# A fused cross-attention, self-attention and feed-forward kernel: context subtractions and down-weight casts in the drain of the self-attention

## The chip, the cores and the metric

The kernel runs on one core of a Trainium2 chip. The metric is the device time of one execution in microseconds, the median of the runs shown. TensorE multiplies, VectorE, ScalarE and GpSimd do the work between the products, SyncE issues the transfers. The engines run each its own program and meet at semaphores.

## The reference

`x` has 64 sequences of 32 tokens with 256 features, 2048 tokens in all. Three sublayers follow each other, each added to its input:

```
x = x + xattn(layernorm(x), ctx)     # 16 heads, 257 context rows for each sequence
x = x + attn(layernorm(x))           # 32 query heads, 8 key heads, causal over 32 tokens
x = x + ffn(layernorm(x))            # the last sublayer

# ffn: 256 -> 1024 -> 256
gated = silu(x @ w_gate.T) * (x @ w_up.T)
out   = gated @ w_down.T
# attn, for each head: softmax(q k / 8) v, then the heads' outputs @ o_w.T
```

Everything is in 32-bit floats.

## The kernel before

**Numbers in two parts.** The products of the self-attention's projections and of the feed-forward layer are made of three passes in a rounded 32-bit format (`product`, L802): each operand is split into a high part (a rounding cast) and a low part (operand minus high part), and high by high, high by low and low by high are added. So every operand of such a product costs a cast on one engine and a subtraction on another. For the context of the attention the cast is ScalarE's (`ctxH`, L749) and the subtraction VectorE's (`ctxL`, L1313). Both read the context where TensorE left it, in the bank AVS. For the down weights of the feed-forward layer, 128x2048 numbers that were loaded into `rD` long before, the cast is L776 on ScalarE (`WD[:, 0]`) and the subtraction L1364 on VectorE (`WD[:, 1]`, which lies over `rD`).

**The self-attention** goes over 8 tiles of 256 tokens (`u`, NF = 8), each in 8 steps (`r`). A step is written once for each engine in a function `s_step(u, r, cur, prev, par)`. It is a software pipeline: what a step projects has its scores made two steps later, its weights transposed three steps later (TensorE L1018), spread into a block-diagonal form by ScalarE (`spread_weights`, L737), multiplied with the values four steps later (TensorE L1029, into AVS, then L749), and its context multiplied with the output weights five steps later (L1054, the three passes of L806 to L808). `alive(r, lag, cur, prev)` says whether the work of that lag exists in this step. `sctx_evac` counts the casts L749, `sctx_lo` the subtractions L1313, `bd_act` the spreads, `sweights_ready` GpSimd's last softmax multiplication (L585).

**The drain** of the self-attention is `s_step(NF, r, False, True, 0)` for r = 0 to 4: nothing new is projected, what is on its way is finished. It is mixed with the start of the feed-forward stage by `f_tiles` (L386), whose order is the same on all engines: drain 0, drain 1, feed-forward step 0 of tile 0, drain 2, feed-forward step 1, drain 3, drain 4, feed-forward steps 2 to 7, and then the other tiles.

In a drain step, in program order:

- TensorE: scores (r < 2), transposes of the weights (r < 3), the context product L1029 (r < 4; it waits for the spread of the step before and for the subtraction of the step before, since it overwrites AVS), in step 0 the last layernorm transposes L818, and the output product (it waits for the low part of the context of the step before).
- ScalarE: spread (even steps ahead of the exponential, odd steps behind the cast), exponential (r < 2), the cast L749 (r < 4), in step 1 the cast of the down weights L776, in step 0 the evacuation of two layernorm transposes (L631).
- VectorE: in step 4 the residual L1307, the subtraction L1313 of the context that the step before cast, mask (L1325), maximum (L1331), sum (L1347) and reciprocal (L1351) of the softmax (r < 2), in step 2 the subtraction of the down weights L1364, in step 0 the low parts of the layernorm L1141 (two), in step 4 the residual L1373.
- GpSimd: shift by the maximum (L578) and multiplication with the reciprocal (L585) (r < 2).

**A feed-forward step** (`f_step(t, j, ...)`, 8 for each tile of 256 tokens) multiplies gate and up weights (12 products of 256 columns, as the output product has 12), ScalarE takes the SiLU of the gate (L794; the first one is preceded by the load of its table), VectorE multiplies by up (L1405), GpSimd casts the hidden numbers (L613), VectorE subtracts (L1411), and two steps later TensorE multiplies by the down weights. Between them VectorE carries pieces of the next layernorm (`norm`, L1115 to L1134). The first down product, in feed-forward step 2, waits for `wd_lo`.

Of the kernel before, what the change touches and what calls it, by code (L numbers as in the profile page):

```python
# [8 lines left out]
ALU = mybir.AluOpType  # L9
# [53 lines left out]
def perceiver(nc, a, out):  # L63
    ctx = ExitStack()
    with ctx:
# [176 lines left out]
        AVS = ps[:, 5, :]  # L242
# [243 lines left out]
        def _(pool):  # L486
# [70 lines left out]
            def s_step(u, r, cur, prev, par):  # L557
                n = 8 * u + r
                w, g = r // 2, r % 2

                def add():

                    if r == 0 and not prev:
                        pool.wait_ge(op_done, NT)
                    pool.wait_ge(srope_mul, n + 1)
                    a1, a2 = (x[g][:, 0:4 * P].rearrange("p (c t s) -> p c t s", c=2, s=32) for x in (r1, r2))
                    if g == 0:
                        nc.gpsimd.tensor_tensor(rk[:, w % 2], r1[0][:, 4 * P:], r2[0][:, 4 * P:],
                                                ALU.add).then_inc(skeys_added, 1)
                    nc.gpsimd.tensor_tensor(rq[:, w % 2, g].rearrange("p (t c s) -> p c t s", c=2, s=32), a1, a2,  # L570
                                            ALU.add).then_inc(srope_added, 1)

                i = r % 2
                scores = sm[:, i].rearrange("p (g t) -> p g t", g=8)
                if alive(r, 2, cur, prev):

                    pool.wait_ge(smax_ready, n - 1)
                    nc.gpsimd.tensor_tensor(scores, scores, smax[:, i].unsqueeze(2).to_broadcast([P, 8, 32]),  # L578
                                            ALU.subtract).then_inc(sshifted, 1)
                if cur and g:  # L580
                    add()
                if alive(r, 2, cur, prev):

                    pool.wait_ge(srcp_ready, n - 1)
                    nc.gpsimd.tensor_tensor(scores, scores, srcp[:, i].unsqueeze(2).to_broadcast([P, 8, 32]),  # L585
                                            ALU.mult).then_inc(sweights_ready, 1)
                if cur and not g:
                    add()
                if r == 3 and cur and not is_tile(u, NF - 1):
                    split_lo(u + 1, 1 - par)  # L590
                if cur and not prev and r in (2, 4, 5):
                    if r == 2:
                        pool.wait_ge(ld_o, 16)
                    for k in {2: (0,), 4: (1,), 5: (2, 3)}[r]:
                        four = slice(4 * k, 4 * k + 4)
                        nc.gpsimd.tensor_copy(WOH[0][:, four], WOS[:, four]).then_inc(wo_hi, 1)
                if is_tile(u, NF - 1) and g:

                    pool.wait_ge(wf_hi, w + 1)
                    nc.gpsimd.tensor_tensor(GL[w // 2][:, w % 2], rF[w // 2][:, w % 2], GH[w], ALU.subtract).then_inc(wf_lo, 1)  # L600
# [17 lines left out]
        def _(act):  # L618
# [91 lines left out]
            def s_step(u, r, cur, prev, par):  # L710
# [55 lines left out]
                if is_tile(u, NF - 1) and not g:  # L766
# [3 lines left out]
                    if r == 4:  # L770
                        act.wait_ge(sqk_done, 8 * u + 4)
                    nc.scalar.copy(GH[w], rF[w // 2][:, w % 2]).then_inc(wf_hi, 1)
                if not cur and r == 1:

                    act.wait_ge(ld_d, 16)
                    nc.scalar.copy(WD[:, 0], rD).then_inc(wd_hi, 1)  # L776
                if not cur and r == 0:

                    for k in range(2):
# [21 lines left out]
        def _(pe):  # L801
# [267 lines left out]
            def f_step(t, j, cur, prev, after, odd):  # L1069
# [18 lines left out]
                if (j >= 2 and cur) or (j < 2 and prev):  # L1088

                    jm = (j + 6) % 8  # L1090
                    pe.wait_ge(hidden_ready, n - 1)
                    if j == 2 and not prev:
                        pe.wait_ge(wd_lo, 1)
                    for s in range(2):
                        last = product(DN(odd == (j >= 2))[:, s], [(hT[:, j % 2, 0, s * P:(s + 1) * P], hT[:, j % 2, 1, s * P:(s + 1) * P])],
                                       [(WD[:, 0, jm], WD[:, 1, jm])], first=jm == 0, last=jm == HC - 1)
                    last.then_inc(down_done, 1)
# [8 lines left out]
        def _(dve):  # L1106
# [173 lines left out]
            def s_step(u, r, cur, prev, par):  # L1280
# [22 lines left out]
                if prev and r in (4, 5):  # L1303
# [1 line left out]
                    dve.wait_ge(sproj_done, 8 * u + r - 4)  # L1305
                    xt = xres[:, bass.ds(2 * u - 6 + r, 1)].rearrange("p o d -> p (o d)")
                    nc.vector.tensor_tensor(xt, xt, OPS[r - 4], ALU.add).then_inc(sresid_done, 1)  # L1307
                if alive(r, 5, cur, prev):

                    if r == 5 and not prev:  # L1310
                        dve.wait_ge(u_lo, 2)
                    dve.wait_ge(sctx_evac, n - 4)
                    nc.vector.tensor_tensor(ctxL[1 - g].rearrange("p k t -> p (k t)"), AVS,  # L1313
                                            ctxH[:, 1 - g].rearrange("p k t -> p (k t)"), ALU.subtract).then_inc(sctx_lo, 1)
# [41 lines left out]
                if cur and not prev and r >= 4:  # L1356
# [1 line left out]
                    dve.wait_ge(wo_hi, r - 3)  # L1358
                    four = slice(4 * r - 16, 4 * r - 12)
                    nc.vector.tensor_tensor(WOH[1][:, four], WOS[:, four], WOH[0][:, four], ALU.subtract).then_inc(wo_lo, 1)  # L1360
                if not cur and r == 2:

                    dve.wait_ge(wd_hi, 1)
                    nc.vector.tensor_tensor(WD[:, 1], rD, WD[:, 0], ALU.subtract).then_inc(wd_lo, 1)  # L1364
                if not cur and r == 0:

                    for k in range(2):
# [148 lines left out]
```

## Time and profile before

| what | value |
|---|---|
| median of 3 runs | 1203.85 us (1203.25 to 1203.86) |
| profiled execution, its own time | 1203.85 us |
| its span, first to last instruction | 1202.1 us |
| TensorE busy | 1152.7 us (96%) |
| VectorE busy | 890.6 us (74%) |
| GpSimd busy | 623.5 us (52%) |
| ScalarE busy | 587.0 us (49%) |
| mean granted clock of TensorE | 0.988 |

The lines of a view in order of time give start and length in microseconds, the engine, the line of the kernel, the operation, output and input, and in brackets how long the engine sat idle before and what ended that. Groups of like instructions stand as one line with a count. TensorE's instructions are pipelined, so a product starts 0.12 us after the one before though each is shown with 0.28 us. "Issue" is a wait for nothing that the profile shows. The granted clock is a share of 2.4 GHz: 1.00 is 2.4 GHz, 0.50 is 1.2 GHz.

### The profile page before, as it was taken

Reading aid. Unit: us, or ns where it says so; the run is one execution under the profiler, and the core shown is the slowest. Engines: PE = TensorE matmul, PEld = TensorE weight load, DVE = VectorE, ACT = ScalarE, POOL = GpSimd, SP = SyncE. Lnnn points to the kernel's source line nnn. Section 1 sums busy time; section 2 is a strip of 40 time slices with the busy share of each in tenths; the row PEclk is TensorE's granted clock in tenths of the full one; section 3 lists DMA queues with packets and bytes.
Section 4 is the critical chain, followed back from the end, with each engine's and each line's share of the span. In section 5 each row is a group of like instructions: output and inputs, shape, how many; then the busy total and the mean of one; then the engine's idle time right before and its main releaser. Section 6 shows DMA issues by size and latency. Waiting matters only on the chain. (4 is left out here: it accounts for less than half of the span.)

```text
span 1202.1 us, 31291 instructions
## 1 busy us (share of the span) xinstructions
PE 1152.7 (96%) x10592; PEld 968.5 (81%) x10592; DVE 890.6 (74%) x1996; ACT 587.0 (49%) x1785; POOL 623.5 (52%) x764
## 2 busy tenths in 40 slices
PE   7999999999999999999998799999999999789998
PEld 6868878888787887888876688878878888689998
DVE  5466878778787787877875897778777788556774
ACT  3444444444444444444454566666766667612221
POOL 0277656566565665656664665545554546312221
PEclk9999999999999999999998999999999999899999
DMA  9512111121111111121121300000000000000000
GB/s 346 190 54 72 54 55 52 54 70 53 54 53 58 66 53 54 53 63 60 53 68 39 140 2 1 1 2 2 1 2 1 2 1 1 1 2 18 17 17 19
DMA packets 26535, 57.23 MB, mean 48 GB/s; under 512 B 3136, under 2 KB 7616, under 8 KB 24768
## 3 DMA queue, kind: packets, MB, share of 16 engines
q1 hardware_dynamic: 26432, 55.96, 14.3%
q8 instruction: 51, 0.84, 0.3%
q14 instruction: 52, 0.43, 0.1%
HBM read 53.86 MB, written 2.10 MB: 47 GB/s over the span
## 5 line engine op out<-in xcount | busy, mean ns | idle before, releaser
L806 PE MATMUL ps<-rounded 128*128 128x256 f32 (+1 forms) x992 | 292.9, 295 | 6.3 <-issue 2.9
L807 PE MATMUL ps<-rounded 128*128 128x256 f32 (+1 forms) x992 | 283.1, 285 | 0.0
L808 PE MATMUL ps<-rounded 128*128 128x256 f32 (+1 forms) x992 | 283.0, 285 | 0.0
L513 POOL TENSOR_TENSOR words<-words 128x384 f32<-128x384 f32 x128 | 132.1, 1032 | 219.6 <-DVE words L1232 218.9
L647 ACT ACTIVATE words<-ps,words 128x257 f32<-128x257 f32 x256 | 119.5, 472 | 212.3 <-DVE words L1215 212.3
L868 PEld LDWEIGHTS ps<-words 128*128 128x128 f32 x1536 | 182.5, 192 | 42.6 <-issue 32.9
L806 PEld LDWEIGHTS ps<-rounded 128*128 128x128 f32 x992 | 187.6, 189 | 34.8 <-issue 31.1
L868 PE MATMUL ps<-words 128*128 (+1 forms) x1536 | 209.1, 284 | 0.0
L808 PEld LDWEIGHTS ps<-rounded 128*128 128x128 f32 x992 | 188.1, 190 | 1.5
L807 PEld LDWEIGHTS ps<-rounded 128*128 128x128 f32 x992 | 188.0, 189 | 1.4
L737 ACT COPY words<-ps 32x256 f32<-32x256 f32 x256 | 93.0, 363 | 59.2 <-PE ps L1018 56.9
L1227 DVE TENSOR_TENSOR words<-ps,words 128x384 f32<-128x384 f32 x128 | 70.9, 554 | 57.3 <-PE ps L868 56.2
L655 ACT COPY words<-ps 128x512 f32<-128x512 f32 x128 | 75.2, 587 | 73.6 <-PE ps L890 70.8
L613 POOL CAST rounded<-words 128x256 fp32r<-128x256 f32 x64 | 30.5, 477 | 127.2 <-DVE words L1405 127.2
L570 POOL TENSOR_TENSOR words<-words 128x512 f32<-128x512 f32 x64 | 82.4, 1288 | 25.6 <-DVE words L1339 25.6
L837 PE MATMUL ps<-words 64*128 64x257 f32 x512 | 91.4, 434 | 3.7 <-ACT words L640 2.6
L1215 DVE TENSOR_REDUCE words<-ps 128x2 f32<-128x514 f32 x128 | 87.6, 684 | 1.2 <-PE ps L837 1.2
L849 PE MATMUL ps<-words 128*64 128x128 f32 x1024 | 85.0, 285 | 1.4 <-POOL words L513 0.3
L578 POOL TENSOR_TENSOR words<-words 128x256 f32<-128x256 f32 x64 | 39.5, 617 | 86.6 <-DVE words L1331 84.9
L1319 DVE TENSOR_TENSOR words<-ps,words 128x768 f32<-128x768 f32 x64 | 52.5, 821 | 41.4 <-PE ps L808 41.4
L494 POOL TENSOR_TENSOR words<-words 128x512 f32<-128x512 f32 x64 | 81.6, 1275 | 0.0
L1029 PE MATMUL ps<-words 128*64 128x256 f32 x512 | 70.7, 397 | 10.0 <-DVE rounded L1313 10.0
(110 smaller groups left out, 2323.3 us busy)
## 6 DMA issues: line engine op xcount, KB each, us to landing
words<-in_kvT SPq DMA_DIRECT2D x64, 257.0 KB, 2.7
words<-in_kvn SPq DMA_DIRECT2D x64, 256.0 KB, 2.9
words<-in_pairs SPq DMA_DIRECT2D x8, 1024.0 KB, 7.0
words<-in_x SPq DMA_DIRECT2D x2, 1024.0 KB, 9.5
words<-in_qS SPq DMA_DIRECT2D x1, 2048.0 KB, 9.5
words<-in_gu SPq DMA_DIRECT2D x2, 1024.0 KB, 9.2
words<-in_oS SPq DMA_DIRECT2D x1, 2048.0 KB, 7.8
out<-words SPq DMA_DIRECT2D x8, 256.0 KB, 2.1
```

The lines of the kernel that those rows point to most:

```text
L494: nc.gpsimd.tensor_tensor(nraw[:, i], nraw[:, i], NCOS, ALU.mult).then_inc(rows_mul, 1)
L513: nc.gpsimd.tensor_tensor(m1[:, i], m1[:, i], m2[:, i], ALU.add).then_inc(rope_added, 1)
L570: nc.gpsimd.tensor_tensor(rq[:, w % 2, g].rearrange("p (t c s) -> p c t s", c=2, s=32), a1, a2, ALU.add).then_inc(srope_added, 1)
L647: nc.scalar.activation(at[:, i, e], SC(t, p)[:, e], ACT.Exp, bias=nmax[:, i, e:e + 1], accum_out=rsum[:, i, e:e + 1]).then_inc(exp_done, 1)
L737: last = nc.scalar.copy(dst, TRS[32 * b:32 * b + 32].rearrange("p (k c s) -> p k c s", k=4, c=2))
L806: nc.tensor.matmul(o, wh, xh, start=first and j == 0, stop=False)
L807: nc.tensor.matmul(o, wh, xl, start=False, stop=False)
L808: ins = nc.tensor.matmul(o, wl, xh, start=False, stop=last and j == n - 1)
L837: last = nc.tensor.matmul(SC(t, p)[:, e], xq[rows, par, p % 2, p // 2], KT[rows, p // 2], start=True, stop=True)
L849: last = nc.tensor.matmul(QT[64 * e:64 * e + 64, 0:P], SM[:, (p + 7) % 8, c, 64 * e:64 * e + 64], m1[:, 1 - i, c * P:(c + 1) * P], start=c ...
L868: last = nc.tensor.matmul(QB(i)[:, cols], A[:, kc, p, cols], hnT[:, kc, tok], start=kc == 0, stop=kc == KD - 1)
L1215: nc.vector.reduce_max(nmax[:, i], SC(t, p), AX.X, negate=True).then_inc(mx_ready, 1)
```

## The change

In the drain, VectorE subtracts a context at the end of the step in which ScalarE casts it (steps 0 to 3) instead of at the start of the next. The subtraction at the start of step 0, for the context of the last regular step, stays; those at the start of steps 1 to 4 are gone. The down weights are cast by GpSimd in two halves of 128x1024, at the end of steps 0 and 1, instead of by ScalarE at once in step 1; the wait for their load goes with the first half. VectorE subtracts them in two halves, at the end of steps 2 and 3 behind the context's subtraction, instead of at once in step 2. The first down product waits for both halves. The regular steps of the loops are the same.

```diff
--- before.py
+++ after.py
@@ -594,6 +594,12 @@
                     for k in {2: (0,), 4: (1,), 5: (2, 3)}[r]:
                         four = slice(4 * k, 4 * k + 4)
                         nc.gpsimd.tensor_copy(WOH[0][:, four], WOS[:, four]).then_inc(wo_hi, 1)
+                if not cur and r < 2:
+
+                    if r == 0:
+                        pool.wait_ge(ld_d, 16)
+                    rows = slice(4 * r, 4 * r + 4)
+                    nc.gpsimd.tensor_copy(WD[:, 0, rows], rD[:, rows]).then_inc(wd_hi, 1)
                 if is_tile(u, NF - 1) and g:
 
                     pool.wait_ge(wf_hi, w + 1)
@@ -770,10 +776,6 @@
                     if r == 4:
                         act.wait_ge(sqk_done, 8 * u + 4)
                     nc.scalar.copy(GH[w], rF[w // 2][:, w % 2]).then_inc(wf_hi, 1)
-                if not cur and r == 1:
-
-                    act.wait_ge(ld_d, 16)
-                    nc.scalar.copy(WD[:, 0], rD).then_inc(wd_hi, 1)
                 if not cur and r == 0:
 
                     for k in range(2):
@@ -1090,7 +1092,7 @@
                     jm = (j + 6) % 8
                     pe.wait_ge(hidden_ready, n - 1)
                     if j == 2 and not prev:
-                        pe.wait_ge(wd_lo, 1)
+                        pe.wait_ge(wd_lo, 2)
                     for s in range(2):
                         last = product(DN(odd == (j >= 2))[:, s], [(hT[:, j % 2, 0, s * P:(s + 1) * P], hT[:, j % 2, 1, s * P:(s + 1) * P])],
                                        [(WD[:, 0, jm], WD[:, 1, jm])], first=jm == 0, last=jm == HC - 1)
@@ -1305,7 +1307,7 @@
                     dve.wait_ge(sproj_done, 8 * u + r - 4)
                     xt = xres[:, bass.ds(2 * u - 6 + r, 1)].rearrange("p o d -> p (o d)")
                     nc.vector.tensor_tensor(xt, xt, OPS[r - 4], ALU.add).then_inc(sresid_done, 1)
-                if alive(r, 5, cur, prev):
+                if alive(r, 5, cur, prev) and (cur or not r):
 
                     if r == 5 and not prev:
                         dve.wait_ge(u_lo, 2)
@@ -1358,10 +1360,16 @@
                     dve.wait_ge(wo_hi, r - 3)
                     four = slice(4 * r - 16, 4 * r - 12)
                     nc.vector.tensor_tensor(WOH[1][:, four], WOS[:, four], WOH[0][:, four], ALU.subtract).then_inc(wo_lo, 1)
-                if not cur and r == 2:
-
-                    dve.wait_ge(wd_hi, 1)
-                    nc.vector.tensor_tensor(WD[:, 1], rD, WD[:, 0], ALU.subtract).then_inc(wd_lo, 1)
+                if not cur and r < 4:
+
+                    dve.wait_ge(sctx_evac, n - 3)
+                    nc.vector.tensor_tensor(ctxL[g].rearrange("p k t -> p (k t)"), AVS,
+                                            ctxH[:, g].rearrange("p k t -> p (k t)"), ALU.subtract).then_inc(sctx_lo, 1)
+                if not cur and r in (2, 3):
+
+                    dve.wait_ge(wd_hi, r - 1)
+                    rows = slice(4 * r - 8, 4 * r - 4)
+                    nc.vector.tensor_tensor(WD[:, 1, rows], rD[:, rows], WD[:, 0, rows], ALU.subtract).then_inc(wd_lo, 1)
                 if not cur and r == 0:
 
                     for k in range(2):
```

## Rows read from the trace of the kernel before

**Rows 1.** The page's head: the span

```profile
span 1202.1 us, 31291 instructions
```

**Rows 2.** Waits of TensorE, 1028 to 1061 us: total, times, longest

```profile
PE ps L1029 <- DVE rounded L1313: 9.0, 3, 5.4
```

**Rows 3.** Stretches: length, each engine's busy us, TensorE's granted clock, DMA share, GB/s

```profile
1046.00:1050.60 4.60, 4.60 (x20) 3.52 (x21) 2.03 (x1) 0.59 (x1) 0.00 (x0) 0.50 0.00 0
...
1052.20:1055.30 3.10, 0.06 (x3) 0.06 (x3) 2.14 (x7) 0.38 (x1) 0.56 (x1) 1.00 0.00 0
...
1059.10:1190.00 130.90, 130.90 (x1105) 130.75 (x1106) 88.05 (x299) 28.02 (x73) 27.85 (x58) 1.00 0.04 15
```

**Rows 4.** TensorE in time, 1036 to 1060: start, length, line, idle before

```profile
1036.18 1.08 PE L1029 MATMUL ps<-words 128*64 128x256 f32 x8 [0.47 <-DVE rounded L1313]
1037.20 0.38 PE L806 MATMUL ps<-rounded 128*128 128x256 f32 x1
...
1040.15 0.38 PE L1018 MATMUL ps<-words 128*128 128x128 f32 x2
1045.98 1.98 PE L1029 MATMUL ps<-words 128*64 128x256 f32 x8 [5.45 <-DVE rounded L1313]
...
1055.27 1.08 PE L1029 MATMUL ps<-words 128*64 128x256 f32 x8 [3.04 <-DVE rounded L1313]
1056.28 0.39 PE L806 MATMUL ps<-rounded 128*128 128x256 f32 x1
...
1059.10 0.38 PE L806 MATMUL ps<-rounded 128*128 128x256 f32 x1 [1.11 <-DVE rounded L1313]
```

**Rows 5.** ScalarE in order of time, 1038 to 1057 us

```profile
1038.35 1.48 ACT L737 COPY words<-ps 32x256 f32<-32x256 f32 x4
1039.85 1.90 ACT L776 CAST rounded<-words 128x2048 fp32r<-128x2048 f32 x1
1041.77 1.28 ACT L794 ACT_TABLE_LOAD   x1
...
1043.35 1.47 ACT L737 COPY words<-ps 32x256 f32<-32x256 f32 x4
...
1056.39 0.59 ACT L749 CAST rounded<-ps 128x512 fp32r<-128x512 f32 x1 [3.74 <-PE ps L1029]
```

**Rows 6.** VectorE in order of time, 1034 to 1055 us

```profile
1034.68 0.76 DVE L1141 TENSOR_TENSOR rounded<-ps,rounded 128x256 fp32r<-128x256 f32 x2 [0.23 <-ACT rounded L631]
1035.36 0.68 DVE L1313 TENSOR_TENSOR rounded<-ps,rounded 128x512 fp32r<-128x512 f32 x1
...
1043.48 0.42 DVE L1405 TENSOR_TENSOR words<-ps,words 128x256 f32<-128x256 f32 x1 [4.82 <-ACT words L794]
...
1045.15 0.68 DVE L1313 TENSOR_TENSOR rounded<-ps,rounded 128x512 fp32r<-128x512 f32 x1
...
1052.68 0.42 DVE L1405 TENSOR_TENSOR words<-ps,words 128x256 f32<-128x256 f32 x1 [4.65 <-ACT words L794]
...
1054.44 0.68 DVE L1313 TENSOR_TENSOR rounded<-ps,rounded 128x512 fp32r<-128x512 f32 x1
```

**Rows 7.** GpSimd in order of time, 1036 to 1045 us

```profile
1036.90 0.62 POOL L578 TENSOR_TENSOR words<-words 128x256 f32<-128x256 f32 x1 [1.75 <-DVE words L1331]
...
1044.08 0.40 POOL L613 CAST rounded<-words 128x256 fp32r<-128x256 f32 x1 [4.72 <-DVE words L1405]
```

**Rows 8.** Lines L596 and L1360 (ns, first and last start); VectorE at 676 us

```profile
L596 POOL CAST rounded<-words x4: 1032/1036/1041, 675.8 to 695.0; 128x1024 fp32r<-128x1024 f32 x4
...
L1360 DVE TENSOR_TENSOR rounded<-words,rounded x4: 1225/1363/1846, 685.2 to 704.3; 128x1024 fp32r<-128x1024 f32 x4
...
675.75 0.41 DVE L1325 SCALAR_TENSOR_TENSOR words<-ps,words 128x256 f32<-128x256 f32 x1
676.08 0.72 DVE L1129 SCALAR_TENSOR_TENSOR words<-words 128x1 f32<-128x1 f32 x1
```

**Rows 9.** A stretch of slow clock between the two attentions

```profile
640.00:645.00 5.00, 3.69 (x20) 2.52 (x21) 4.05 (x10) 1.79 (x7) 1.74 (x3) 0.61 0.00 0
```

## The prediction

> **What bounds the kernel now.** I read, in this order, the time and span, the waits of TensorE, TensorE's work by stretches, and then the drain on each engine in order of time. The span is 1202.1 us [rows 1] and the profiled run took 1203.85 us, which is also the median of the three runs (1203.25 to 1203.86), so 1.75 us lie around the span and a microsecond of span is a microsecond of the time. In the feed-forward stage TensorE is busy in 130.90 of 130.90 us at the full clock [rows 3]: what starts that stage earlier ends the kernel earlier by as much. Just ahead of it, from 1028 to 1061 us, TensorE waits 9.0 us in three waits, all in front of the context product (L1029) and all ended by VectorE's subtraction of the context (L1313) [rows 2]. The single waits stand in order of time [rows 4]: 0.47 us at 1036.18, 5.45 us at 1045.98, 3.04 us at 1055.27, and 1.11 us at 1059.10 in front of the last output product. After the 5.45 us the clock is at 0.50 for 4.60 us of work [rows 3], which at the full clock would take 2.30 us. So 10.07 us of waits and 2.30 us of slow clock, 12.4 us, are all that can be had here.
>
> I call the steps of the drain 0 to 4, their context products AV(0) to AV(3), the evacuation and rounding of a context on ScalarE (L749) cast(r), and its subtraction on VectorE sub(r). The two feed-forward steps that lie between them are F0 (after step 1) and F1 (after step 2).
>
> Why the waits are there: VectorE subtracts a context only at the start of the next step. Sub(1) stands behind F0's hidden product (L1405), and that waits for ScalarE: spread(1) (L737) to 1039.83, the cast of the down weights 1039.85 to 1041.75, the table load at 1041.77, and the SiLU [rows 5]. VectorE gets to L1405 at 1043.48 and to sub(1) at 1045.15 [rows 6]. AV(2) overwrites the bank that sub(1) reads, so it starts only at 1045.98. Sub(2) stands behind F1's hidden product in the same way, and that one needs a gate product that TensorE can issue only after AV(2).
>
> **Part 1: sub(r) in the step of its cast.** Neither work nor count changes: five subtractions of 0.68 us before and after. One is where it was, at the start of step 0; four move.
>
> Step 0. VectorE idles 0.23 us before its two subtractions at L1141 (1034.68), and sub(0) follows at 1035.36 [rows 6]. Sub(0) now goes first and fills that idle time, so AV(1) loses its 0.47 us and starts at 1035.71. The mask that follows on VectorE starts about 0.2 us earlier, and with it the softmax chain to spread(1), which ends at 1039.83 - 0.20 = 1039.63. What sub(0) is put ahead of is L1141 (0.76 us for two); F0's gate product needs them only after 1036.7, when they are long done.
>
> Step 1. AV(1) takes 1.02 us (1036.18 to 1037.20), the 24 products behind it 2.95 us (1037.20 to 1040.15) [rows 4]: TensorE is free at 1035.71 + 1.02 + 2.95 = 1039.68. The transposes of step 2 need spread(1): 1039.63 and a hop of 0.15 (sub ends 1055.12, AV starts 1055.27 [rows 4, 6]) make 1039.78; with 0.38 us for them AV(2) comes at 1040.16. Sub(1) is out of the way: cast(1) ran ahead of spread(1) at 1038.35, and the reciprocal in front of sub(1) is older than GpSimd's last softmax multiplication, which ended at 1044.08 - 4.72 = 1039.36 and took 0.62 as its twin does [rows 7]; so sub(1) is done by 38.74 + 0.68 = 1039.42. AV(2) gains 5.82 us, and with no such gap in front of it the clock stays up.
>
> **Part 2: the down weights leave ScalarE.** The table load waits for no more than spread(1) (1039.63) and the end of the first gate product (about 1039.80): I take 1039.80 in place of 1041.77, of which 1.90 us is the removed cast [rows 5]. VectorE's hidden product follows the load by 1.71 us (1041.77 to 1043.48), spread(2) by 1.58 us (to 1043.35) [rows 5, 6]: 1041.51 and 1041.38. Spread(2) ends 1.47 us later, 1042.85, cast(2) of 0.59 us [rows 5] at 1043.44. AV(2) was over at 1041.24 and doesn't hold it.
>
> VectorE is through F0 at 1041.51 + 1.67 (1043.48 to 1045.15) = 1043.18 and now waits for cast(2). This is the wait that the change adds; behind it stand half a weight subtraction and F1's hidden product. Sub(2) runs from 1043.48 to 1044.16, AV(3) starts 0.15 us later, at 1044.31; TensorE was free at 1040.16 + 1.02 + 2.95 = 1044.13. So the 3.04 us become 0.18.
>
> Half the weight subtraction follows 0.60 us after the start of sub(2), at 1044.08, and takes 1.23 us where no GpSimd work is beside it, up to 1.85 us at worst (1225 to 1846 ns for the same 128x1024 form [rows 8]). F1's hidden product could start at about 1044.7 (gate product over at 1044.28, SiLU 0.39) and starts at 1045.27. From it to the next subtraction lie 1.76 us (1052.68 to 1054.44 [rows 6]): sub(3) at 1047.03 to 1047.71, when cast(3) (1044.31 + 1.08 + 0.59 = 1046.0) is long done. The last output product starts at 1047.8 in place of 1059.10 (its hop there is 0.06 us). TensorE was free at about 1047.0, so 0.8 us of wait stays, now behind VectorE. The second half of the weights (1.2 us) and the residuals come after it; the first down product reads them behind 24 products (2.95 us), at 1050.7, against 1048.9.
>
> GpSimd's two casts are priced by the same form earlier: 1.03 to 1.04 us [rows 8]. The first falls into the 1.75 us that GpSimd idles before 1036.90, the second into the 4.72 us before 1044.08 [rows 7]. The data landed long ago (the load was issued in the stage before), so the wait on it is free. If they took 1.6 us (stretched like the worst subtraction) the first would still about fit; without that room it would push the softmax chain by what is over, 0.1 us or so.
>
> **Sum.** 59.10 - 47.80 = 11.3 us: waits 10.07 less the 0.16 + 0.18 + 0.8 that stay, which is 8.9, and the slow clock's 2.3. 1203.85 - 11.3 = 1192.5 us. Bounds: with nothing left of any wait, 12.4 us, 1191.4. With the weight half at 1.85 us, 0.6 later, 1193.1. If the table load did not move at all, 1.97 later, 1194.5.
>
> What speaks against GpSimd: beside one of its 128x1024 casts (first at 675.8 us, 1.03 us long) a one-column VectorE instruction of two SBUF inputs that starts at 676.08 takes 0.72 us and ends with the cast, while L1325, from PSUM and SBUF, takes its usual 0.41 [rows 8]. In the drain the first cast would lie beside sub(0), L1141, and L1325, all from PSUM and SBUF, the second beside no VectorE work. The Trainium skill ("SBUF — State Buffer", section "SBUF: two separate sides") says that GpSimd and VectorE arbitrate for one port pair, which whoever starts first holds for its whole instruction, VectorE wanting it for two-port modes and for two SBUF inputs. By that rule too the casts hold nothing up here; the trace agrees (0.72 and 0.41 us).
>
> **Rivals.**
> A, the clock drops anyway. At 640 to 645 us TensorE was still busy 3.69 of 5 us and the clock fell to a mean of 0.61 [rows 9]; a wait of 3.04 us before 1055.27 left it at 1.00 [rows 3, 4]. So a drop after a shorter wait can't be excluded. In the new drain the longest wait is 0.8 us, near 1047, and the saturated stage follows. At half clock for 4.6 us of work, as here, 2.3 us are lost: 1194.8; for twice that, 4.6 us: 1197.1.
> B, GpSimd's casts hold up every VectorE instruction beside them. For: the 0.72 us. Against: the 0.41. The mask at about 1035.75 would wait for the cast's end at 1036.2, so the chain from there is 0.4 us later, and with the weight half at 1.85 us together 1.0: 1193.5.
> C, it does less than it says: sub(2) or sub(3) stays behind work that I have not seen, and one of the two late waits comes back in full (3.04 us): 1195.5.
> D, slower. The place is the start of the feed-forward stage: if the clock dropped there and stayed down, each two microseconds at half clock would lose one. It decides from 22.6 us at half clock, 11.3 lost; 28 us give 1206.5. Against it: the stretch of slow clock that the trace shows here ended while TensorE was working without a gap [rows 3].
>
> **How the numbers follow.** Forecast 1192.5 with 0.74 (within 1191.4 to 1194.5), A 0.12, B 0.07, C 0.05, D 0.02. The range 1191.1 to 1195.8 holds the forecast with its bounds, B, C and the mild half of A, with 0.3 us for the spread of the runs; what is left out is the rest of A, D and the tails. A measurement of this kernel tells 0.2%, 2.4 us, from no change. Faster by more has 0.97 (forecast, A, B, C less a little), within it 0.01, slower by more 0.02 (D).
>
> **What would show it.** Right: no wait over 1 us before L1029 in the drain; AV(2) near 1040.2, AV(3) near 1044.3, the last output product near 1047.8; the table load right behind spread(1), near 1039.8; two GpSimd casts near 1.04 us in former idle time; clock 1.00 through the drain. Wrong: a wait for L1313 of several us that is left (C), a stretch at 0.50 after 1047 (A, D), the first GpSimd shift of step 1 later than 1036.9 or a VectorE mask of more than 0.42 us (B).

## The result, and the profile after

The changed kernel took 1189.91 us (median of 4 runs, 1189.58 to 1191.02) beside 1203.86 us of the kernel before (1203.25 to 1205.27): a ratio of 0.9888, with a 95% interval from 0.9874 to 0.9902. That is 13.95 us less where 11.3 were forecast, and it lies 1.2 us under the low end of the range. The profiled run took 1190.07 us. The first line of its page:

```profile
span 1188.3 us, 31293 instructions
```

TensorE in the drain of the changed kernel, in order of time (start, length, line, operation, and the idle time before it), to be read beside [rows 4]. Lines of the old numbering are two higher from TensorE's program on: L1011 is L1013, L1029 is L1031, L1313 is L1315 where it stayed and L1366 where it moved, and the passes of `product` are L808 to L810. ScalarE's L737, L749 and L794 are L743, L755 and L796 here, VectorE's L1141, L1325 and L1405 are L1143, L1327 and L1413, and GpSimd's new casts are L602.

```profile
1028.11 0.69 PE L1013 MATMUL ps<-words 128*64 128x64 f32 x16 [0.99 <-issue]
...
1033.45 1.08 PE L1031 MATMUL ps<-words 128*64 128x256 f32 x8
...
1037.51 0.41 PE L1020 MATMUL ps<-words 128*128 128x128 f32 x2
1037.85 1.08 PE L1031 MATMUL ps<-words 128*64 128x256 f32 x8
...
1041.92 1.08 PE L1031 MATMUL ps<-words 128*64 128x256 f32 x8
...
1045.31 0.38 PE L808 MATMUL ps<-rounded 128*128 128x256 f32 x1 [0.70 <-DVE rounded L1366]
```

There is no wait in front of a context product any more. AV(1), AV(2) and AV(3) (1033.45, 1037.85, 1041.92) follow the work before them at once; 0.70 us is left in front of the last output product. The stretch of the drain and the one behind it, with the busy times of the engines and the granted clock:

```profile
1028.00:1046.00 18.00, 16.87 (x152) 13.55 (x152) 11.00 (x29) 10.78 (x26) 7.89 (x11) 1.00 0.01 1
1046.00:1176.00 130.00, 130.00 (x1100) 129.85 (x1099) 88.53 (x300) 28.01 (x73) 27.85 (x58) 1.00 0.04 15
```

The clock is at 1.00 through the drain, where [rows 3] had 0.50 for 4.60 us. ScalarE in the same stretch, to be read beside [rows 5]: the table load stands right behind spread(1), and nothing of the down weights is between them.

```profile
1035.88 1.49 ACT L743 COPY words<-ps 32x256 f32<-32x256 f32 x4
1037.38 1.28 ACT L796 ACT_TABLE_LOAD   x1
1038.68 0.38 ACT L796 ACTIVATE words<-ps 128x256 f32<-128x256 f32 x1
1038.96 1.48 ACT L743 COPY words<-ps 32x256 f32<-32x256 f32 x4
1040.46 0.59 ACT L755 CAST rounded<-ps 128x512 fp32r<-128x512 f32 x1
...
1043.04 0.59 ACT L755 CAST rounded<-ps 128x512 fp32r<-128x512 f32 x1 [0.66 <-PE ps L1031]
```

VectorE, beside [rows 6]: each context is subtracted (L1366) in the step of its cast, the halves of the weights (L1372) come behind it, and the last subtraction stands behind the norm pieces of F1.

```profile
1032.22 0.69 DVE L1366 TENSOR_TENSOR rounded<-ps,rounded 128x512 fp32r<-128x512 f32 x1
1032.83 0.75 DVE L1143 TENSOR_TENSOR rounded<-ps,rounded 128x256 fp32r<-128x256 f32 x2
...
1036.11 0.64 DVE L1366 TENSOR_TENSOR rounded<-ps,rounded 128x512 fp32r<-128x512 f32 x1
1039.09 0.43 DVE L1413 TENSOR_TENSOR words<-ps,words 128x256 f32<-128x256 f32 x1 [2.34 <-ACT words L796]
...
1041.08 0.69 DVE L1366 TENSOR_TENSOR rounded<-ps,rounded 128x512 fp32r<-128x512 f32 x1 [0.24 <-ACT rounded L755]
1041.69 1.22 DVE L1372 TENSOR_TENSOR rounded<-words,rounded 128x1024 fp32r<-128x1024 f32 x1
1042.82 0.42 DVE L1413 TENSOR_TENSOR words<-ps,words 128x256 f32<-128x256 f32 x1
...
1044.57 0.68 DVE L1366 TENSOR_TENSOR rounded<-ps,rounded 128x512 fp32r<-128x512 f32 x1
1045.17 1.21 DVE L1372 TENSOR_TENSOR rounded<-words,rounded 128x1024 fp32r<-128x1024 f32 x1
```

GpSimd, beside [rows 7]: two casts of 1.04 us (L602), and 0.50 us of idle time left between the first one and the next shift.

```profile
1032.90 1.04 POOL L602 CAST rounded<-words 128x1024 fp32r<-128x1024 f32 x1
1034.44 0.62 POOL L578 TENSOR_TENSOR words<-words 128x256 f32<-128x256 f32 x1 [0.50 <-DVE words L1333]
...
1036.84 1.04 POOL L602 CAST rounded<-words 128x1024 fp32r<-128x1024 f32 x1
```

**Three parts of the span.** Since every kernel here runs the same code up to the drain, and TensorE the same products behind it, I cut each trace into three: S, the start of the first score product of drain step 0 (counted from 1000 us); D, from there to the start of the last output product; and R, the rest of the span. Before: S 30.31, D 28.79, R 143.0. After: S 28.11, D 17.20, R 143.0. So 11.6 us came from the drain, as the forecast said (11.3), and 2.2 us from ahead of it, where nothing was changed. That, and how much the slow clock is really worth, is what the experiments had to settle.

### The profile page after: what moved, and what is told of

Read it like the earlier page. It is cut to its first block and busy times, and to the rows that moved or that the text cites. A ratio compares the mean times of both kernels' runs of the same rounds, so it can differ in the third digit from the quotient of the medians.

```text
span 1188.3 us, 31293 instructions
## 1 busy us (share of the span) xinstructions
PE 1148.1 (97%) x10592; PEld 965.7 (81%) x10592; DVE 890.0 (75%) x1997; ACT 585.2 (49%) x1784; POOL 626.6 (53%) x766
## 5 line engine op out<-in xcount | busy, mean ns | idle before, releaser
L808 PE MATMUL ps<-rounded 128*128 128x256 f32 (+1 forms) x992 | 292.2, 295 | 5.3 <-issue 2.3
L810 PE MATMUL ps<-rounded 128*128 128x256 f32 (+1 forms) x992 | 282.5, 285 | 0.0
L808 PEld LDWEIGHTS ps<-rounded 128*128 128x128 f32 x992 | 186.9, 188 | 33.5 <-issue 30.2
L810 PEld LDWEIGHTS ps<-rounded 128*128 128x128 f32 x992 | 187.5, 189 | 1.5
L743 ACT COPY words<-ps 32x256 f32<-32x256 f32 x256 | 93.0, 363 | 58.9 <-PE ps L1020 56.6
L851 PE MATMUL ps<-words 128*64 128x128 f32 x1024 | 84.5, 284 | 1.4 <-POOL words L513 0.3
L578 POOL TENSOR_TENSOR words<-words 128x256 f32<-128x256 f32 x64 | 39.5, 618 | 85.3 <-DVE words L1333 83.6
L1321 DVE TENSOR_TENSOR words<-ps,words 128x768 f32<-128x768 f32 x64 | 52.5, 821 | 41.3 <-PE ps L810 41.2
L913 PE MATMUL ps<-words 128*64 128x128 f32 x1024 | 79.3, 274 | 0.0
```

The lines of the kernel that those rows point to most:

```text
L743: last = nc.scalar.copy(dst, TRS[32 * b:32 * b + 32].rearrange("p (k c s) -> p k c s", k=4, c=2))
L808: nc.tensor.matmul(o, wh, xh, start=first and j == 0, stop=False)
L810: ins = nc.tensor.matmul(o, wl, xh, start=False, stop=last and j == n - 1)
L851: last = nc.tensor.matmul(QT[64 * e:64 * e + 64, 0:P], SM[:, (p + 7) % 8, c, 64 * e:64 * e + 64], m1[:, 1 - i, c * P:(c + 1) * P], start=c ...
```

## The experiments

The table has S, D and R of every trace, in microseconds, with the kernels that I made; the measured ratios stand with each experiment below. Line numbers are those of each kernel itself: the subtraction of the context that is L1313 in the kernel before is L1321, L1322 and L1323 in e4, e9 and e6, L1315 in e3, L1364 in e2 and L1369 in e7.

| trace | S | D | R |
|---|---|---|---|
| before, first | 30.31 | 28.79 | 143.0 |
| before, second (e1) | 31.02 | 30.76 | 142.9 |
| before, third (e10) | 27.64 | 30.98 | 144.4 |
| before, fourth (e11) | 28.43 | 28.72 | 143.0 |
| after, first | 28.11 | 17.20 | 143.0 |
| after, second (e5) | 29.06 | 17.19 | 143.0 |
| subtractions alone (e2) | 30.12 | 20.17 | 142.9 |
| casts alone (e3) | 28.87 | 26.22 | 142.9 |
| first wait filled (e4) | 25.73 | 28.06 | 142.9 |
| both waits filled (e6) | 27.48 | 26.66 | 143.0 |
| second wait filled (e9) | 27.26 | 28.78 | 143.0 |
| casts three times (e7) | 27.84 | 18.61 | 143.0 |
| weights last (e8) | 28.17 | 16.80 | 142.9 |

**The kernel before again: e1, e10 and e11.** The kernel is unchanged. The three are told together, though e10 and e11 came last.

> The kernel before once more, unchanged, for a second trace of it. In the trace after the change the drain's first scores (L1011 in the old numbering) start 2.20 us earlier than in the first trace of the kernel before (1028.11 against 1030.31 us), though nothing ahead of them was changed. Theory chance: the place where TensorE's clock falls ahead of the drain differs from execution to execution; then this trace of the same kernel has its drain start anywhere from 1027.5 to 1031 us, and a different set of slow stretches than the first trace (which had about 10 us of them at 641 us and 3.4 us at 71 us). Theory change: the 2.2 us belong to the change; then the drain starts at 1030.3 us within 0.3 again. The median is 1203.9 us within 1 us by both.

> A third trace of the unchanged kernel before, for the two things that differ from execution to execution. The runs of the kernel before spread from 1198.3 to 1207.4 us, by their mean clock, and those of the kernel with both waits filled only from 1196.5 to 1201.6. Theory: the start of the drain, which is 1030.3 and 1031.0 us in the two traces of before and 1025.7 to 1030.1 us in eight traces of kernels with the same code up to there, lies in that same band; D is one of 28.8 us (one fall), 30.8 us (two) or up to 33 us (the clock slow for most of the drain), and what follows the last output product is 143.0 us. Rival: the kernel before starts its drain at 1030 us or later every time, so something ahead of the drain belongs to the change after all.

> A fourth trace of the unchanged kernel before, with the same expectation as the third: start of the drain between 1025.7 and 1031 us, D one of about 28.8, 30.8 or up to 33 us, 143.0 us behind the last output product; against the rival that the drain of this kernel always starts at 1030 us or later.

Measured: the profiled runs took 1206.54, 1204.78 and 1201.90 us; the median of the twelve runs of e1 is 1205.02, its ratio to the kernel before 1.0001 (0.9985 to 1.0018). In 63 more runs of the kernel before, taken beside e1 to e4, e5 to e8 and e9 to e11, the median is 1204.4 us and the ends are 1198.26 and 1207.36: nine microseconds between executions of one kernel. Divided by their mean granted clock, 27 runs at 0.990 or more have a median of 1201.6 us and 36 below it one of 1205.7. TensorE's waits in the drain are the same in all four traces, and its clock is not. The third trace, context products and last output product:

```profile
1043.31 1.98 PE L1029 MATMUL ps<-words 128*64 128x256 f32 x8 [5.45 <-DVE rounded L1313]
...
1052.66 1.98 PE L1029 MATMUL ps<-words 128*64 128x256 f32 x8 [3.04 <-DVE rounded L1313]
...
1058.62 0.58 PE L806 MATMUL ps<-rounded 128*128 128x256 f32 x1 [1.11 <-DVE rounded L1313]
```

and its stretches:

```profile
1053.00:1056.00 3.00, 3.00 (x14) 1.96 (x11) 0.00 (x0) 0.59 (x1) 0.00 (x0) 0.50 0.00 0
1056.00:1059.00 3.00, 1.89 (x10) 1.59 (x9) 1.02 (x2) 0.00 (x0) 0.00 (x0) 0.50 0.00 0
1059.00:1062.00 3.00, 3.00 (x16) 3.00 (x16) 0.42 (x1) 0.00 (x0) 0.00 (x0) 0.53 0.00 0
```

The fourth, which took 2.9 us less, has the same waits of 5.5 and 3.0 us:

```profile
1044.09 1.98 PE L1029 MATMUL ps<-words 128*64 128x256 f32 x8 [5.47 <-DVE rounded L1313]
...
1053.35 1.08 PE L1029 MATMUL ps<-words 128*64 128x256 f32 x8 [3.04 <-DVE rounded L1313]
...
1057.15 0.39 PE L806 MATMUL ps<-rounded 128*128 128x256 f32 x1 [1.11 <-DVE rounded L1313]
```

Here the context product after the first wait takes 1.98 us (lower level) and the one after the second 1.08 us (upper level); in the third trace both take 1.98 us, and the slow clock lasts into the feed-forward stage (R is 144.4). So the clock falls after the wait of 5.45 us in all four, and after that of 3.04 us in two of four (e1, e10). With e3 and e4 below, which keep the wait of 3.04 us, it is three of six. The slow clock costs 2.1 us in the first and fourth trace, 4.1 in the second, and 4.3 + 1.4 = 5.7 in the third, each taken as D over 26.66 plus R over 143.0; the 26.66 is measured below (e6). An R of 144.4 was not expected: the slow clock of the third trace lasts beyond the last output product. And S of this kernel runs from 27.64 to 31.02 us. The second trace's 31.02 us decided nothing, as it lies just above what chance was given (27.5 to 31) and 0.7 us above what was expected if the 2.2 us belong to the change; the third and fourth decide it. The rival, that this kernel always starts its drain at 30 us or later, falls.

**Both waits filled, one at a time and together: e4, e9, e6.** TensorE gets extra products whose result the real ones overwrite, so that the wait stays and the idleness goes. The edit of e6, in TensorE's drain step ahead of the context product (e4 has only the part for r = 2, e9 only that for r = 3):

```diff
+                if not cur and r in (2, 3):
+
+                    if r == 3:
+                        pe.wait_ge(h_sum, 1)
+                    for _ in range(3 if r == 2 else 2):
+                        for s in range(2):
+                            cols = slice(P, 2 * P)
+                            product(GU[:, 0, s * FT:(s + 1) * FT] if r == 3 else GU[:, 1, s * FT:(s + 1) * FT],
+                                    [(GH[2 * kc + s][:, cols], GL[kc][:, s, cols]) for kc in range(KD)],
+                                    [(hF[:, 0, kc, 0:FT], hF[:, 1, kc, 0:FT]) for kc in range(KD)])
                 if alive(r, 4, cur, prev):
```

> The kernel before, and in drain step 2, ahead of the context product, TensorE computes the second gate and up product of the feed-forward stage three extra times (36 products, about 4.3 us; its result is overwritten by the real one). They end near 1044.8 us, inside the wait that ends at 1045.98, so they hold up nothing. If the slow clock after the wait costs its 2.3 us, the time is 1201.6 us (ratio 0.9981), AV(2) takes 1.0 us and the clock stays at 1.00. Rival: the slow clock costs nothing because other waits take it up: 1203.9 us.

> The kernel before with only the second wait filled (two extra gate and up products, 24 products, ahead of the context product of drain step 3; h_sum is waited for first). Theory: the clock falls after the first wait of 5.45 us in every execution and after the second of 3.04 us in some; filling the second takes away only the second fall. Then the time goes down by what the second fall costs on average, 1 to 3 us (ratio 0.9975 to 0.9992), less than filling both (0.9963), and D is 28.8 us or, where the first fall lasts longer, up to 30. Rival: the second wait costs nothing by itself, since the clock falls after it only where it was slow before: ratio 0.9995 or more.

> The kernel before with both waits filled: three extra gate and up products ahead of the context product of drain step 2 (36 products, 4.3 us in a wait of 5.45) and two ahead of that of drain step 3 (24 products, 2.85 us in a wait of 3.04); their results are overwritten by the real ones. Filling only the first left a fall of the clock after the second (1048.2 us in e4). Theory: with both filled the clock stays at 1.00, D is 28.79 - 2.2 = 26.6 us, and the time is 2.2 to 4.2 us under the kernel before: ratio 0.9965 to 0.9982. Rival: the clock falls for another reason in the drain (its mix of products), D stays above 28 us and the ratio above 0.9985.

Measured: first filled 1201.16 us, ratio 0.9978 (0.9966 to 0.9990); second filled 1201.01 us, 0.9976 (0.9961 to 0.9992); both 1199.02 us, 0.9963 (0.9948 to 0.9978). In the trace of e4 the first wait is down to 1.26 us and the context product behind it at full speed, but the one after the unfilled wait is at the lower level, though the expectation had the clock stay at 1.00:

```profile
1041.40 1.08 PE L1037 MATMUL ps<-words 128*64 128x256 f32 x8 [1.26 <-DVE rounded L1321]
...
1048.57 1.97 PE L1037 MATMUL ps<-words 128*64 128x256 f32 x8 [3.04 <-DVE rounded L1321]
```

In that of e9 it is the other way round, and in that of e6 neither is slow:

```profile
1043.16 1.08 PE L1039 MATMUL ps<-words 128*64 128x256 f32 x8 [1.22 <-DVE rounded L1323]
...
1050.33 1.08 PE L1039 MATMUL ps<-words 128*64 128x256 f32 x8 [0.22 <-DVE rounded L1323]
...
1054.14 0.39 PE L806 MATMUL ps<-rounded 128*128 128x256 f32 x1 [1.11 <-DVE rounded L1323]
```

```profile
1028.00:1055.00 27.00, 23.66 (x203) 20.49 (x199) 11.46 (x28) 12.07 (x25) 5.29 (x7) 1.00 0.01 2
```

D is 26.66 us with the clock at 1.00, where 28.79 - 2.2 = 26.6 was expected: this is what the work and the waits take with no slow clock. The ratio of 0.9963 lies just beyond the expected 0.9965 to 0.9982. What follows: filling both waits gives the kernel before 2.6 to 6.3 us (the interval of the ratio), where the first trace had shown 2.1. The slower group of runs, which begins at 1203.3 us, is gone too: the 12 runs of e6 end at 1201.57 us, those of e4 at 1202.35. The rival of e9 (the second wait costs nothing by itself, as the clock falls after it only where it was slow before) falls with its interval, though only by 0.0003 from 0.9995. The trace of e4 is the stronger evidence: there the clock was up ahead of the second wait (1.08 us for the context product), fell after it all the same (1.97 us), and D is 28.06 us, 1.4 over 26.66. S of the three is 25.73 to 27.48 us, earlier than in the trace after, and these kernels have nothing of the change: an early start of the drain doesn't need it, and the 2.2 us are within what S differs between executions.

**The subtractions alone: e2.** The kernel after, with the cast and subtraction of the down weights put back (and the first down product waiting for one subtraction again); the diffs of e2 and e3 are cut at the dots:

```diff
-                if not cur and r < 2:
...
-                    nc.gpsimd.tensor_copy(WD[:, 0, rows], rD[:, rows]).then_inc(wd_hi, 1)
...
+                if not cur and r == 1:
+
+                    act.wait_ge(ld_d, 16)
+                    nc.scalar.copy(WD[:, 0], rD).then_inc(wd_hi, 1)
...
-                if not cur and r in (2, 3):
...
+                if not cur and r == 2:
+
+                    dve.wait_ge(wd_hi, 1)
+                    nc.vector.tensor_tensor(WD[:, 1], rD, WD[:, 0], ALU.subtract).then_inc(wd_lo, 1)
```

> Only the context subtractions are moved; ScalarE casts the down weights at once and VectorE subtracts them at once, as before. If the moved subtraction is what removes the 5.45 us wait and the slow clock after it, and the cast on ScalarE only makes the table load and all behind it 1.9 us later, then AV(2) is without a wait, AV(3) comes 1.9 us later than with both parts, and with the whole weight subtraction of 2.28 us ahead of F1's hidden product the last output product comes 3.0 us later: 1192.9 us, ratio to before 0.991. Rival: the two parts need each other, the clock falls in the wait in front of AV(3) and costs 2 us more: 1195 us.

Measured: 1193.89 us, ratio 0.9913 (0.9896 to 0.9930). AV(2) comes without a wait; what is left stands in front of AV(3) and of the last output product, behind the subtraction of the context (L1364 here):

```profile
1039.85 1.08 PE L1029 MATMUL ps<-words 128*64 128x256 f32 x8
...
1045.84 1.08 PE L1029 MATMUL ps<-words 128*64 128x256 f32 x8 [1.86 <-DVE rounded L1364]
...
1050.29 0.39 PE L806 MATMUL ps<-rounded 128*128 128x256 f32 x1 [1.76 <-DVE rounded L1364]
```

D is 20.17 us, 2.97 more than with both parts, where 3.0 were expected. The wait of 1.86 us is followed by a context product at full speed (1.08 us), so the rival, a fall of the clock there, isn't seen.

**The casts alone: e3.** The kernel after, with the context subtractions put back where they were:

```diff
-                if alive(r, 5, cur, prev) and (cur or not r):
+                if alive(r, 5, cur, prev):
...
-                if not cur and r < 4:
-
-                    dve.wait_ge(sctx_evac, n - 3)
...
```

> Only the down weights are moved (GpSimd casts in halves, VectorE subtracts in halves); every context is subtracted at the start of the next step, as before. The table load then comes at 1039.85 in place of 1041.77, and AV(2), AV(3) and the last output product all follow it, 1.9 us earlier: 1202.0 us, ratio 0.9984, with a wait of about 3.5 us in front of AV(2). Rival: that shorter wait leaves the clock at its upper level, which gives another 2.3 us: 1199.7 us, ratio 0.9965.

Measured: 1201.23 us, ratio 0.9991 (0.9975 to 1.0007). The waits:

```profile
1042.61 1.52 PE L1031 MATMUL ps<-words 128*64 128x256 f32 x8 [3.54 <-DVE rounded L1315]
...
1051.28 1.08 PE L1031 MATMUL ps<-words 128*64 128x256 f32 x8 [3.04 <-DVE rounded L1315]
...
1055.09 0.39 PE L808 MATMUL ps<-rounded 128*128 128x256 f32 x1 [1.11 <-DVE rounded L1315]
```

The first wait is 3.54 us, 1.91 less than 5.45: the removed cast, to 0.01 us. The context product behind it takes 1.52 us, between 1.08 and 1.98, so the clock fell in its midst (this wait is followed by a fall too), and D is 26.22 us, 2.6 less than in the first trace before; 1.9 of it is the cast and 0.7 is less work at the lower level. The interval of the ratio holds the expected 0.9984 and leaves out the rival's 0.9965; it holds 1 as well, so that the time alone doesn't show a gain. In the trace the clock did fall, if for a shorter stretch. The two parts give 8.62 (e2) and 2.57 us of D alone and 11.59 together.

**The changed kernel again: e5.** The kernel is unchanged.

> The changed kernel once more, unchanged, with many runs beside the kernel before. I call D the stretch from the first score product of drain step 0 to the start of the last output product; it is 28.79 us in the first trace before, 30.76 us in the second (e1), 17.20 us in the first after. Theory: the waits that are gone are worth 28.79 - 2.2 - 17.2 = 9.4 us in every execution, and the slow clock after them 2.2 to 4.2 us, by whether it falls after one wait or after both; the 2.2 us ahead of the drain were chance. Then the ratio to before is 0.9890 to 0.9905 (1190 to 1191.5 us), and D is 17.2 us within 0.1 with the clock at 1.00. Rival: the 2.2 us ahead of the drain come with the change; then the ratio is 0.9875 or less and the drain starts at 1028.1 us again.

Measured: 1189.83 us, ratio 0.9875 (0.9853 to 0.9898). D is 17.19 us and the clock at 1.00, as in the first trace. The ratio lies outside what I expected (0.9890 to 0.9905) and meets the rival's 0.9875. S is 29.06 us and not 28.1, against the rival; that is one trace, and what settles it are the early starts of e4, e6, e9, e10 and e11, which have nothing of the change. My 4.2 us at most for the slow clock was still too little: it was taken from two traces, and the third then showed 5.7.

**GpSimd's casts made longer: e7.** Two extra casts of the same numbers into a region that is dead by then, ahead of each real one, and a wait that makes sure that the region is dead:

```diff
                         pool.wait_ge(ld_d, 16)
+                        pool.wait_ge(sqk_done, 8 * NF)
                     rows = slice(4 * r, 4 * r + 4)
+                    for k in range(2):
+                        nc.gpsimd.tensor_copy(WQ[1][:, r, 4 * k:4 * k + 4], rD[:, rows])
                     nc.gpsimd.tensor_copy(WD[:, 0, rows], rD[:, rows]).then_inc(wd_hi, 1)
```

> The changed kernel, and GpSimd does two extra casts of the same 1024 columns into a dead region ahead of each real one: 3.1 us where 1.04 us were. Theory: GpSimd had 0.50 us to spare between the first cast and the shift of drain step 1, so two extra casts (2.07 us) push that shift and everything behind it by 1.57 us: D is 18.8 us. Rival: the casts are off the path (the long pole is ScalarE's spread and table load), and D stays at 17.2 us; or they also stretch VectorE's work beside them, and D is above 19.5 us.

Measured: one run, 1191.22 us. GpSimd now goes from cast to shift (L578) without a pause, and TensorE waits 1.37 us for the spread in front of the transposes of step 2:

```profile
1032.62 2.02 POOL L604 CAST rounded<-words 128x1024 fp32r<-128x1024 f32 x2
1034.59 1.04 POOL L605 CAST rounded<-words 128x1024 fp32r<-128x1024 f32 x1
1035.59 0.61 POOL L578 TENSOR_TENSOR words<-words 128x256 f32<-128x256 f32 x1
```

```profile
1038.66 0.41 PE L1023 MATMUL ps<-words 128*128 128x128 f32 x2 [1.37 <-ACT words L746]
...
1046.45 0.38 PE L811 MATMUL ps<-rounded 128*128 128x256 f32 x1 [0.70 <-DVE rounded L1369]
```

D is 18.61 us, 1.4 more than after (1.6 expected). So the first cast is free by the 0.5 us of cover that it has, no more, and the casts don't stretch the path in other ways: D stays under the 19.5 us of that rival, and L1146, VectorE's two subtractions beside the first of them, takes 0.74 us (0.75 after).

**The weights' subtractions a step later: e8.** The remaining 0.70 us stood behind VectorE, with half a weight subtraction in front of F1's hidden product.

```diff
-                if not cur and r in (2, 3):
+                if not cur and r in (3, 4):
 
-                    dve.wait_ge(wd_hi, r - 1)
-                    rows = slice(4 * r - 8, 4 * r - 4)
+                    dve.wait_ge(wd_hi, r - 2)
+                    rows = slice(4 * r - 12, 4 * r - 8)
```

> The changed kernel with VectorE's two half subtractions of the down weights one step later (drain steps 3 and 4, behind the context's subtraction, in place of 2 and 3). The first half then no longer stands in front of F1's hidden product: that starts at once behind its SiLU, 0.4 us earlier, and with it sub(3) and the last output product: D is 16.8 us, of the 0.70 us wait 0.3 us stays, and the first down product still finds both halves done. The time goes down by 0.4 us, less than the runs can tell: ratio to before 0.3 thousandths under that of the changed kernel. Rival: the second half, now ahead of the last residual, holds up the first down product or the hidden product behind it, and what D gains is lost after it.

Measured: 1190.82 us, ratio 0.9884 (0.9862 to 0.9907), beside 0.9875 of e5. The trace shows what the runs can't:

```profile
1044.97 0.39 PE L808 MATMUL ps<-rounded 128*128 128x256 f32 x1 [0.32 <-DVE rounded L1366]
```

D is 16.80 us, 0.4 less than after, and R is unchanged, so nothing is lost behind it. It is the shortest drain of all; as a time it is not told from the changed kernel.

## Why the prediction was wrong

The direction, what removes the waits, and the path through the drain were right, and the chain came out nearly as worked out. Counted from the first scores of the drain, AV(2) was forecast 9.85 us and came 9.74 us behind them, AV(3) 14.00 and 13.81, the last output product 17.49 and 17.20. The steps:

- Sub(0) ahead of L1141 took away the 0.47 us, and the softmax chain of step 1 moved ahead as forecast: its shift starts 6.33 us behind the first scores in place of 6.59.
- The table load followed spread(1) at once (1037.38, spread over at 1037.37). I had it wait for the end of the gate product, 0.17 us later: the gate product ended at about 1037.5, as far as the modelled ends of TensorE's products show it, so the load doesn't wait for it. This is a small miss.
- AV(3) was forecast to wait 0.18 us for the new wait of VectorE on cast(2), and waits for nothing. The new wait itself is 0.24 us of VectorE's time (1041.08 less the end of F0's norm pieces).
- The last output product keeps 0.70 us of wait, behind sub(3), where 0.8 was forecast. In all, the waits fell by 10.07 - 0.70 = 9.4 us; the term was 8.9.
- GpSimd: 1.04 us each, in the idle time named. VectorE beside the first cast is not stretched: L1143 takes 0.75 us for two (0.76 before), and the mask is done in time. The rule of the Trainium skill on the shared port pair ("SBUF — State Buffer", section "SBUF: two separate sides") gave the same, and the trace agrees (0.75 us).

**The step that failed is the slow clock's term.** I took 2.30 us from the one trace of the kernel before (measured as D over 26.66 it is 2.1 there), and made of it an upper bound: "10.07 us of waits and 2.30 us of slow clock, 12.4 us, are all that can be had here". The waits are the same in every execution; the slow clock is not. In four traces of that kernel it costs 2.1, 4.1, 5.7 and 2.1 us, since the wait of 3.04 us, after which the first trace stays at 1.00 [rows 3], is followed by the lower level in two of the four, and in the third the slow clock reaches into the long stretch of products. I even used that row as evidence against a fall (rival A), when it was one draw. The low end of the range, 1191.1, rested on this bound and on the spread of three runs (0.6 us) that happened to lie close; 63 runs spread over 9.1 us. With 9.4 us of waits and 2.1 to 5.7 us of slow clock the forecast would have been a gain of 11.5 to 15.1 us, a time of 1188.8 to 1192.4 us.

The medians ask for more than the traces give on average: e5 is 14.7 us under the kernel before, of which 9.4 us are waits and 5.3 us the rest, where the slow clock of the four traces averages 3.5 us. Filling both waits gave 5.5 us (2.6 to 6.3), which holds both; four traces are too few to say how often each fall comes, and that stays open.

In the two executions that were profiled beside the result, D fell by 11.6 us, close to the 11.3 of the forecast (0.5 us more of waits, 0.2 us less of slow clock), and the other 2.2 us came ahead of the drain. So for that pair the excess lies ahead of the drain, where nothing was changed. The clock's slow stretches there differ: in slices of 5 us, their length times (1 - granted clock) adds up to 10.2 us in the first trace before and 8.6 in the first after, and to 3.4 us (e4, whose S is the lowest) up to 10.2 over the thirteen traces. That accounts for a part of what S differs, 1.6 of the 2.2 us here; where the rest comes from isn't shown. The 2.2 us are no part of the change: S spreads from 25.7 to 31.0 us over kernels that are the same up to there, and the two ends belong to kernels without it. The medians show nothing of it either: the two filled waits leave 1199.02 us, the changed kernel beside them 1189.83, and the difference of 9.2 us is that of D, 26.66 - 17.2 = 9.5, within the runs' spread.

The rivals: A, a fall of the clock in the new drain, was not seen in five traces with the moved subtractions (after, e2, e5, e7, e8). B, GpSimd holding up VectorE, fell with the durations and with e7. C, a late wait that comes back in full, was not seen, nor D.

## What to carry to other kernels

Split a gain into the waits, which repeat in every execution, and the slow clock behind them, which doesn't: price the second from several traces, or bound it by all the work that could run at the lower level up to the next long stretch of products and a little into it (1.4 us in e10), and not by what one trace shows. A wait removed in front of TensorE, where TensorE's work bounds the time behind it, is worth its length plus that. And where a product waits to overwrite a bank, look for the reader that was put into a later step of another engine's program: moved to the step in which its data is ready, the same work cost one wait of 0.24 us on VectorE here, and no wait in front of a context product.

## What the runs showed of the hardware

The same wait of TensorE was followed by a fall of its clock in one execution and not in another. Apart from the 3.04 us wait in the drain, there is one of 1.7 us near 68 us, in code that is the same in all kernels. In the first trace before:

```profile
69.44 0.70 PE L837 MATMUL ps<-words 64*128 64x257 f32 x4 [1.71 <-ACT words L640]
```

```profile
70.00:75.00 5.00, 5.00 (x32) 3.83 (x30) 2.54 (x6) 2.02 (x7) 2.06 (x3) 0.66 0.24 88
```

and in the first trace after:

```profile
69.55 0.70 PE L839 MATMUL ps<-words 64*128 64x257 f32 x4 [1.72 <-ACT words L646]
```

```profile
70.00:75.00 5.00, 5.00 (x46) 4.09 (x43) 3.24 (x7) 2.57 (x10) 2.40 (x5) 1.00 0.26 92
```

The stretch behind it runs at a mean clock of 0.66 in the one and at 1.00 in the other. It isn't the change: the second trace of the kernel before has 0.68, the second of the changed kernel (e5) 0.66, and the third and fourth of the kernel before have 1.00. Why it falls in one and not in the other is not shown here; the code up to there is the same. Between executions of one kernel the time goes with the clock: over the 27 and 36 runs above, a mean clock of 0.990 and more or less than that divides them into medians of 1201.6 and 1205.7 us, though within the faster group the runs still lie from 1198.26 to 1203.47. The changed kernel, with no wait over 1 us in its drain, spreads over 4.1 us in ten runs (1187.44 to 1191.54).
